# A linear-attention and transformer kernel: the fourth head group's denominators by DMA, and the rotary tables scaled in the projections

**Profile.** The page is one execution under the profiler, slowest core; times in us unless marked ns, Lnnn a source line. Parts: engine busy times, 40 slices in busy tenths (PEclk is TensorE's granted clock), DMA queues, the critical chain, the costliest instruction groups (busy, mean ns, idle before and its releaser), DMA issues.

```text
span 3463.7 us, 95621 instructions
## 1 busy us (share of the span) xinstructions
PE 3326.9 (96%) x36960; PEld 2502.9 (72%) x36960; DVE 2668.9 (77%) x8256; ACT 2518.6 (73%) x5629; POOL 1542.7 (45%) x1547
## 2 busy tenths in 40 slices
PE   7889888887899999999999999999999999999999
PEld 4555455554588788788788788788788888888887
DVE  4777777787687887887887887887887788787786
ACT  5667766666577777777777777777777777777775
POOL 4444444444444444444444444444444444444443
PEclk9999999999999999999999999999999999999999
DMA  6766686656422222222222222222222222222211
GB/s 157 159 137 135 132 163 145 125 106 111 127 58 69 70 62 67 70 65 69 68 64 66 70 67 66 70 65 63 72 67 64 71 66 62 73 67 62 71 45 43
DMA packets 289957, 293.87 MB, mean 85 GB/s; under 512 B 40960, under 2 KB 221536, under 8 KB 288992
## 3 DMA queue, kind: packets, MB, share of 16 engines
q1 hardware_dynamic: 289504, 287.74, 35.1%
HBM read 104.89 MB, written 58.73 MB: 47 GB/s over the span
## 4 chain that ended last, share of the span: by engine, by line
PE 74%; DVE 0%; POOL 0%; ACT 0%; issue 0%; DVEq 0%; POOLq 0%; ACTq 0%
PE f_ps L1595 19%; PE f_ps L1703 17%; PE f_ps L1715 10%; PE f_ps L1680 6%; PE f_ps L1659 4%; PE f_ps L1600 3%; PE f_ps L1622 3%; PE f_ps L1640 3%; PE f_ps L1669 2%; PE f_ps L1629 2%; PE f_ps L1708 2%; PE f_ps L1644 2%; PE f_ps L1687 1%; PE f_ps L1581 0%; PE f_ps L1582 0%; ACT pr L1511 0%
## 5 line engine op out<-in xcount | busy, mean ns | idle before, releaser
L1265 POOL TENSOR_TENSOR turned<-qk,rot 128x256 f32<-128x256 f32 x512 | 439.2, 878 | 1258.2 <-ACT qk L1478 1233.6
L1703 PEld LDWEIGHTS f_ps<-hnT,w_s 128*128 128x128 f32 x5120 | 591.7, 192 | 62.6 <-issue 59.8
L1703 PE MATMUL f_ps<-hnT,w_s 128*128 128x128 f32 x5120 | 592.5, 275 | 2.1 <-DVE hnT L1403 2.1
L1347 DVE CUSTOM_DVE_ANT_0 pr<-f_ps,masks_s 128x192 f32<-128x192 f32 x1024 | 323.0, 353 | 349.9 <-PE f_ps L1629 349.9
L1511 ACT ACTIVATE pr<-pr,nmax,rnorm 128x192 f32<-128x192 f32 x1024 | 545.3, 535 | 33.9 <-DVE nmax L1354 33.9
L1364 DVE TENSOR_SCALAR pr<-pr,rsum 128x192 f32<-128x192 f32 x1024 | 441.6, 492 | 9.0
L1595 PE MATMUL f_ps<-wqkv_s,early_s 128*128 128x512 f32 x768 | 351.9, 594 | 4.2 <-ACT qk L1478 2.8
L1715 PE MATMUL f_ps<-w_s,act_u 128*128 128x256 f32 x1536 | 352.7, 379 | 0.0
L1595 PE MATMUL f_ps<-wqkv_s,hT 128*128 128x512 f32 x768 | 350.6, 592 | 0.0
L717 ACT ACTIVATE weights<-t_ps,four_s 128x1024 f32<-128x1024 f32 x320 | 326.7, 1133 | 28.5 <-PE t_ps L873 28.4
L1272 POOL TENSOR_TENSOR rnorm<-ssq,f_mhalf 128x8 f32<-128x8 f32 x128 | 250.3, 1955 | 135.0 <-DVE ssq L1325 135.0
(11 more groups left out here) (158 smaller groups left out, 7121.8 us busy)
## 6 DMA issues: line engine op xcount, KB each, us to landing
vw<-vw SPq DMA_DIRECT2D x628, 128.0 KB, 2.5
qkT<-parts_dram SPq DMA_DIRECT2D x384, 128.0 KB, 5.9
kT<-kT SPq DMA_DIRECT2D x124, 256.0 KB, 2.7
parts_dram<-shared SPq DMA_DIRECT2D x64, 384.0 KB, 2.7
xnT_dram<-xnT SPq DMA_DIRECT2D x8, 1025.0 KB, 5.9
early_s<-x_dram SPq DMA_DIRECT2D x8, 1024.0 KB, 8.1
xn_dram<-xn SPq DMA_DIRECT2D x8, 1024.0 KB, 5.3
attn_dram<-ao SPq DMA_DIRECT2D x8, 1024.0 KB, 10.3
```

Of the source, the lines that this page charges most:

```text
L1265: g.tensor_tensor(turned[:, heads, f], qk[:, heads, z], sines, ALU.mult).then_inc(done, 1)
L1347: last = v.tensor_tensor_reduce(out=chances(h), in0=ps[:, SCORES[p], k * 256:k * 256 + BAND], in1=mask_of(it)[:, HALF - k * HALF:HALF - k ...
L1703: last = mm(ps[:, UP[j // 2], o:o + P], w1_s[:, l, c, half * FULL + j * P:half * FULL + j * P + P], hnT[:, c, :], start=(c == 0), stop=(c ...
```

**Old kernel.**

| what | us |
|---|---|
| median of 3 runs | 3465.46 (3454.14 to 3469.72) |
| time of the profiled execution | 3465.49 |
| span of the profiled execution | 3463.7 |
| TensorE busy in the span | 3326.9 (96%) |
| VectorE busy | 2668.9 (77%) |
| ScalarE busy | 2518.6 (73%) |
| GpSimd busy | 1542.7 (45%) |
| last instruction of the first part on VectorE ends | 871.56 |
| first multiplication of the second part on VectorE starts | 877.38 |

**Computes.**

```python
def _L0_attn_ref(hidden_states, Wq, Wk, Wv, Wo):
    q = (hidden_states @ Wq.T).reshape(b, t, NUM_HEADS, FEATURE_DIM).transpose(0, 2, 1, 3)
    ...
    q = taylor_feature_map(q)
    k = taylor_feature_map(k)
    kv = jnp.cumsum(k[..., None, :] * v[..., :, None], axis=2)
    y = jnp.einsum('bhtD,bhtdD->bhtd', q, kv)
    z = jnp.cumsum(k, axis=2)
    denom = jnp.sum(q * z, axis=-1, keepdims=True) + EPS
    y = y / denom
    ...
    return y @ Wo.T

def _layer(x, wqkv, qs, ksc, wo, lg, lb, w1, b1, w2, b2):
    ...
    q = l2norm(q) * qs
    k = l2norm(k) * ksc
    q, k = rotary_xpos(q, k)
    o = local_attention(q, k, v)
    ...

xn = _layernorm(x, axis=-1)
x = x + _L0_attn_ref(xn, ...) + _L0_ffn_ref(xn, ...)
```

**Modification.** Two pieces, both in the first part. The fourth group's denominators are read, inverted, written and spread as the other groups' are, with the write after GpSimd's normalisation of the third group; the per-tile shuffle and reciprocal go, there and in the last sequence. In the projection the fourth group's eight tiles are normalised after the sums, three before the fifth subtraction and one behind each later one. The scaling of the tables moves from two points in each of two attentions to the end of the last two projections, two quarters in each.

```diff
             def invert(b, g):
-
-                i, row = b * (GROUPS - 1) + g, ONE[g % 2]
...
+            def write_den(b, g):
+
+                sp.wait_ge(den_inverse, b * GROUPS + g + 1)
                 if g >= 1:
-                    sp.wait_ge(y_group, i)
-                sp.dma_start(den[row:P:VP, :], den_flat[:, :]).then_inc(den_out, 16)
+                    sp.wait_ge(y_group, b * (GROUPS - 1) + g)
+                elif b >= 1:
+                    sp.wait_ge(y_ready, b * TILES)
+                sp.dma_start(den[ONE[g % 2]:P:VP, :], den_flat[:, :]).then_inc(den_out, 16)
...
+                    read_den(b, g)
+                    write_den(b, g)
+                read_den(b, GROUPS - 1)
                 if b + 1 < B:
                     store_xn(b + 1)
                 if b + 2 < B:
                     load(b + 2)
+                write_den(b, GROUPS - 1)
                 if b + 1 < B:
                     heads(b + 1)
...
             def normalise(b, t):
...
                 if t == 0:
-                    dve.wait_ge(yT_ready, 2 * (b * GROUPS + GROUPS))
                     dve.wait_ge(y_group, b * (GROUPS - 1) + g)
-                else:
-                    dve.wait_ge(y_tile, i)
-                v.stream_shuffle(den[:, cols], yT[:, g, cols], [ONE[odd]] * 32).then_inc(den_ready, 1)
-                dve.wait_ge(den_ready, i + 1)
-                v.reciprocal(den[:, cols], den[:, cols]).then_inc(rden_ready, 1)
-                dve.wait_ge(rden_ready, i + 1)
+                    dve.wait_ge(spread, SPREADS * (b + 1))
                 v.scalar_tensor_tensor(yT[:, g, cols], yT[:, g, cols], keep_s[:, odd:odd + 1], den[:, cols], ALU.mult, ALU.mult)\
...
             def project(b, last=None):
                 if last is not None:
-                    for t in range(3):
-                        normalise(last, t)
-                for m in range(BLOCKS // 2):
+                    invert_den(last, GROUPS - 1)
+                for m in range(2):
+                    subtract_high(b, m)
+                if last is not None:
+                    spread_den(last, GROUPS - 1)
+                for m in range(2, BLOCKS // 2):
                     subtract_high(b, m)
                 dve.wait_ge(xnT_ready, b * TILES + TILES)
                 v.reduce_sum(xsum[:, :, :], xnT[:, :, 1:].rearrange("p c (t n) -> p c t n", n=P), AX).then_inc(xsum_ready, 1)
                 if last is not None:
-                    normalise(last, 3)
+                    for t in range(3):
+                        normalise(last, t)
                 for m in range(BLOCKS // 2, BLOCKS):
+                    subtract_high(b, m)
                     if last is not None:
-                        normalise(last, m)
-                    subtract_high(b, m)
+                        normalise(last, m - 1)
+                if last is not None:
+                    normalise(last, TILES - 1)
+                if b > len(later):
+                    for quarter in range(2):
+                        scale_tables(2 * (b - len(later) - 1) + quarter)
...
-                    if following is not None and g % 2 and b >= len(later):
-                        scale_tables((b - len(later)) * 2 + g // 2)
...
             attention(B - 1, None)
-            for t in range(3):
-                invert_tile(t)
+            invert_den(B - 1, GROUPS - 1)
+            spread_den(B - 1, GROUPS - 1)
             for t in range(TILES):
-                normalise_tile(t)
-                if t + 3 < TILES:
-                    invert_tile(t + 3)
+                normalise(B - 1, t)
```

More of the change, by code:

```diff
@@ L112, in taylor_block @@
         weights = sb("weights", [P, RING * GH, 512])
-        tail_den = weights[:, 0:2, :].rearrange("p a n -> p (a n)")
         bsum = sb("bsum", [TILES, TH, VP])
@@ L167, in taylor_block @@
         y_pair = sem("y_pair")
-        den_ready = sem("den_ready")
-        rden_ready = sem("rden_ready")
         y_tile = sem("y_tile")
@@ L183, in taylor_block @@
         PIECE = SEQ // 4
+        SPREADS = 2 * (GROUPS - 1) + 1
         UNITS = [(kind, i, pair) for kind, i, pair in
@@ L220, in load, with read_den @@
                 sp.dma_start(xs[:, :, :], x[b].rearrange("(t p) d -> p t d", p=P)).then_inc(x_in, 16)
-            def invert(b, g):
-                i, row = b * (GROUPS - 1) + g, ONE[g % 2]
+            def read_den(b, g):
                 sp.wait_ge(yT_ready, 2 * (b * GROUPS + g) + 2)
-                sp.dma_start(den_flat[:, :], yT[row:P:VP, g, :]).then_inc(den_in, 16)
-                sp.wait_ge(den_inverse, i + 1)
+                sp.dma_start(den_flat[:, :], yT[ONE[g % 2]:P:VP, g, :]).then_inc(den_in, 16)
+            def write_den(b, g):
+                sp.wait_ge(den_inverse, b * GROUPS + g + 1)
                 if g >= 1:
-                    sp.wait_ge(y_group, i)
-                sp.dma_start(den[row:P:VP, :], den_flat[:, :]).then_inc(den_out, 16)
+                    sp.wait_ge(y_group, b * (GROUPS - 1) + g)
+                elif b >= 1:
+                    sp.wait_ge(y_ready, b * TILES)
+                sp.dma_start(den[ONE[g % 2]:P:VP, :], den_flat[:, :]).then_inc(den_out, 16)
             def store_xn(b):
@@ L290, in _ @@
                             sp.dma_start(dst, src).then_inc(landed, 16)
-                    invert(b, g)
+                    read_den(b, g)
+                    write_den(b, g)
+                read_den(b, GROUPS - 1)
                 if b + 1 < B:
@@ L331, in normalise @@
             def normalise(b, n):
-                pool.wait_ge(spread, 2 * (b * (GROUPS - 1) + n) + 2)
+                pool.wait_ge(spread, SPREADS * b + 2 * n + 2)
                 for c in range(0, SEQ, PIECE):
@@ L404, in invert_den @@
             def invert_den(b, g):
-                dve.wait_ge(den_in, 16 * (b * (GROUPS - 1) + g + 1))
+                dve.wait_ge(den_in, 16 * (b * GROUPS + g + 1))
                 v.reciprocal(den_flat[:, :], den_flat[:, :]).then_inc(den_inverse, 1)
             def spread_den(b, g):
-                dve.wait_ge(den_out, 16 * (b * (GROUPS - 1) + g + 1))
+                dve.wait_ge(den_out, 16 * (b * GROUPS + g + 1))
                 v.stream_shuffle(den[:, :], den[:, :], [ONE[g % 2]] * 32).then_inc(spread, 1)
             def keep_den(b, g):
-                dve.wait_ge(spread, 2 * (b * (GROUPS - 1) + g) + 1)
+                dve.wait_ge(spread, SPREADS * b + 2 * g + 1)
                 v.tensor_scalar_mul(den[:, :], den[:, :], keep_s[:, g % 2:g % 2 + 1]).then_inc(spread, 1)
@@ L423, in normalise @@
                 if t == 0:
-                    dve.wait_ge(yT_ready, 2 * (b * GROUPS + GROUPS))
                     dve.wait_ge(y_group, b * (GROUPS - 1) + g)
-                else:
-                    dve.wait_ge(y_tile, i)
-                v.stream_shuffle(den[:, cols], yT[:, g, cols], [ONE[odd]] * 32).then_inc(den_ready, 1)
-                dve.wait_ge(den_ready, i + 1)
-                v.reciprocal(den[:, cols], den[:, cols]).then_inc(rden_ready, 1)
-                dve.wait_ge(rden_ready, i + 1)
-                v.scalar_tensor_tensor(yT[:, g, cols], yT[:, g, cols], keep_s[:, odd:odd + 1], den[:, cols], ALU.mult, ALU.mult)\
[L433 to L450, removed]
+                    dve.wait_ge(spread, SPREADS * (b + 1))
+                v.scalar_tensor_tensor(yT[:, g, cols], yT[:, g, cols], keep_s[:, odd:odd + 1], den[:, cols], ALU.mult, ALU.mult)\
                     .then_inc(y_tile, 1)
```

**Outcome.** Change in run time: -0.3%.

The kernel after took 3453.56 us (median of 7 runs, 3447.32 to 3458.28) against 3463.14 us (7 runs, 3454.14 to 3469.72) before: a ratio of 0.997 with a 95% interval of 0.9958 to 0.9983, so 6 to 14 us faster.

What follows compares the result with a forecast made beforehand. The prediction took the first part, about 870 us, to be set by TensorE's order of work, with engines waiting in a ring in each projection's first half. Projections 6 and scaling 1: 3465.5 - 6 - 1 = 3458 us, range 3449 to 3468.

Steps and rivals of the forecast that it cites:

- The scaling's term: Scaling, 16 multiplications of about 0.49 us, leaves four points of attention for two projections' ends: perhaps 1 us net gain.
- The first half of the projection: Tile steps delay the first subtraction 2.1 us; without them 0.8 to 1.0 us returns, seven projections about 6 us.
- In the second half TensorE runs without such a gap: Projection's second half: no TensorE idle like the 1.60 us before the values' matmuls, so lighter VectorE work brings nothing.
- The shuffle and the tail: Projection's 1.28 us shuffle hides behind GpSimd's first subtraction; first part's tail ends near 869.5 instead of 871.6, taken as 0.
- the danger that the transfer would queue behind the megabyte of the next input: Transfer lands 3 us late before the third subtraction; each projection loses 2 us more than it gains, 3478 us; slower 0.04.

Runs made afterwards that it cites:

- The transfers alone: Kernel after with the scaling of the tables put back into the two attentions; 3462.77 us against 3464.43 before, ratio 0.9994.
- the scaling's move alone: Kernel before with only the scaling moved to the end of the last two projections, denominators' tile steps kept; 3460.45 us, ratio 0.999.

**Why the prediction was right and where it was not.**

**The total.** 3458 us with a range of 3449 to 3468 was forecast, and 3453.56 us was measured, 0.3% under before and so within half a per cent. The size was near by luck: of the forecast 7 us, 6 were to come from the projections and 1 from the scaling, and the traces show 1.5 and 6.2. Two terms missed by some 5 us each, in opposite directions.

**The main cause** of the gain is the new place of the scaling of the rotary tables on VectorE. In the sixth and seventh attention it stood ahead of the reciprocal of the first group's denominators; SyncE, which works through its program in order, waits for that reciprocal before it issues the twelve loads of the fourth group's heads (in six traces of as many kernels they began 0.66 to 0.70 us behind its end); TensorE then stood 1.87 us (sixth attention) and 3.01 us (seventh) for them. After the change both waits are gone, and the two attentions fell from 136.8 to 130.6 us. With the scaling put back alone they took 135.2 us and the kernel 3462.8 us, within the scatter of before. With the scaling left in attention but behind the reciprocal they took 129.8 us and the kernel 3459.1 us, against 3464.4 us before. The two traces with the scaling ahead of the reciprocal show 135.2 and 136.8 us, the four with it elsewhere 128.9 to 130.7. The proof is in a pair of kernels made to enlarge it: 2.3 us of useless sums in seven attentions made the kernel 3478.8 us ahead of the reciprocal and 3451.5 us behind it. TensorE's waits for the loads grew by 16.7 us with them ahead, and its waits for VectorE did not grow (16.0 us against 21.3).

**The scaling's term was mis-sized.** The prediction gave "perhaps 1 us net gain" for it, from its time on VectorE and with no look at what stands behind it: the work delayed a transfer that another engine issues. In the pair of traces it was worth 3.1 us for each of the two attentions, more than the 1.8 and 2.1 us by which the loads came late. Behind each wait the granted clock was 0.81 for 9 us, an estimated 1.7 us more.

**The first half of the projection was right in its mechanism.** With the tile steps gone from its head, the first subtraction, 2.1 us late before, is on time after. 0.8 to 1.0 us was to be given back; 0.7 us was, and the idle time ahead of the values' matmuls fell from 1.60 to 0.88 us.

**"In the second half TensorE runs without such a gap, so its lighter VectorE work brings nothing" failed.** It brought a loss. The tiles' multiplications and additions now stand behind the subtractions, where GpSimd subtracts at the same time; two multiplications took 1.25 and 1.26 us instead of 0.34 and one addition 1.13 us instead of 0.29, TensorE's output tiles waited, and 0.5 us of the 0.7 went. With the eight tiles normalised where GpSimd is idle, a projection took 38.0 us instead of 38.5. "SBUF — State Buffer" of the Trainium skill (Who interferes with whom) says that a VectorE instruction with two inputs in SBUF contends with a GpSimd instruction that reads SBUF, and that the order of issue decides which of the two is blocked. The trace agrees: GpSimd's subtraction ran from 252.53 to 253.68 us, and the multiplication that started 0.05 us behind it, at 252.58, ended at 253.83, 0.15 us behind its end.

**The shuffle and the tail** came out as forecast: the full-width shuffle hid between two subtractions, the tail took 19.0 us instead of 19.2 although VectorE stood 4.51 us for the transfer, and the danger that the transfer would queue behind the megabyte of the next input did not show: in no projection did VectorE wait for it. Inside the tail the steps were sized too long. In the kernel before, GpSimd's normalisation ended at 859.64 us and not at about 860.3, which is a row of VectorE; in the kernel after, the shuffle started 1.9 us behind the issue of the transfer (852.33 to 854.25) and not 3.

**What stays open.** The transfers alone gained 2.1 us and the scaling's move alone 3.5 us by their ratios, 5.6 together, while both at once gained 10.4 (5.9 to 14.5). Whether the difference is scatter or whether the two help each other was not settled. The scaling had a second point, in the fourth group of each of the two attentions, ahead of the third group's reciprocal; the added sums stood only in the second group, so they show what the first point can cost, and what the second one costs by itself was not tested. The traces of single executions put 7.7 us into projections and scaled attentions; an attention that neither kernel changed can differ by more than half of that from trace to trace (the second one took 65.0 us with the scaling's move alone and 69.5 with the transfers alone).

**What to carry to other kernels.**

An engine with time to spare can still be in the way. Before you place side work on it, follow each of its next semaphores to the engine that issues transfers in order, and see what stands in that queue behind the wait. Put side work behind the last instruction that a transfer queue waits for. Price a wait of TensorE with the clock in the window behind it, and lay VectorE's two-input instructions where GpSimd is idle.

**What the runs showed of the hardware.**

- Behind waits of TensorE of 1.87 and 3.01 us (before), 1.92 us (after) and 3.74 us (with the useless sums ahead of the reciprocal) came 9 to 10 us with a granted clock of 0.81 to 0.83, although the engine was busy for 8.3 to 9.7 us of them; behind 1.43 us (after) it stayed at 1.00. The prediction had no such term. With the clock at 1.2 GHz instead of 2.4 for the missing share, each cost an estimated 1.7 us beside the wait.
- Two-input multiplications of 128 x 128 on VectorE took 0.34 us alone and up to 1.26 us when GpSimd subtracted at the same time. The 1.25 us one ended 0.15 us behind GpSimd's subtraction.
- From the first of the twelve loads to the first matmul that used them it was 14.4 us in the kernel before (612.76 to 627.12), 14.4 us with the scaling behind the reciprocal, and 13.3 to 14.0 us with the added sums. Over all attentions with such a wait in the eight traces it was 12.8 to 14.5 us, so the same late start does not always make the same wait. SyncE's time for the twelve issues varied as well, from 5.57 us (before, sixth attention) to 7.11 us (with the sums ahead).
- About 30 us into many attentions TensorE stood 0.7 to 3.2 us for nothing that the profile names, in all eight kernels, with and without the change; it is part of the scatter. Of the 18 such pauses longer than 1.6 us between 20 and 850 us of the eight traces, 17 began at most 1.5 us behind or 0.3 us ahead of the start of a 16 KB packet of the instruction queue, where one lies that near to 17% of random moments. That points to the loading of instructions; no run changed it, so the cause is not shown.
